# Passage from the second to the third layer of a four-layer graph network: adj low parts on VectorE, copies and masks earlier, dot-product sums spread out, adj loads ahead of weight loads

### What is the reference?

```
x = layernorm(x + L0(x, adj))
x = layernorm(x + L1(x, adj))
x = layernorm(x + L2(x, adj, adj))
x = layernorm(x + L3(x, adj))

L1:  h = x @ edge_w;  e = where(adj > 0, h @ h.T, -9e15)
     out = adj * (softmax(x @ node_w) * softmax(e, axis=1)) @ (x @ weight) + bias
L2:  gate_a = sigmoid([adj @ x, x] @ Wa.T + ba);  gate_b likewise with Wb, bb
     h = x @ W_sa
     e = where(adj != 0, exp(-leaky_relu(s_left[:, None] + s_right[None, :])), 0)
     x_a = (e / (sum(e) + 1e-5)) @ h;  x_b = adj @ (x @ W_gcnb) + b_gcnb
     out = sigmoid(gate_a * x_a + gate_b * x_b)
```

### What does the change do?

During the last tile of L1 and the first chunk of L2: the low parts of adj halves 0 to 3 go from GpSimd to VectorE; `copy_left(0)`, `leak` and `exponent_half` of half 0 go in between the last transposed copies; `masked_half(0, 0)` and the diagonals go earlier on VectorE; the `sum_dots` of the last three tiles are put apart in ScalarE's order; `adj_low(4)` and `adj_low(5)` go in front of `add_z`; the load of adj half 4 is issued ahead of L2's weights; `left_rows(3)` is issued by TensorE after `adj(0, 6)` rather than after `adj(0, 7)`, and `copy_left(3)` stands two slots later on ScalarE.

```diff
@@ -910,11 +910,15 @@
             exponent(NT - 1, 1)
             high(NT - 2, 3)
             sum_dots(act, NT - 4)
+            high(NT - 1, 0)
+            high(NT - 1, 1)
+            copy_left(act, 0)
+            leak(act, 0, 0)
+            high(NT - 1, 2)
+            exponent_half(act, 0, 0)
+            high(NT - 1, 3)
             high_half(act, 0, 0)
             high_half(act, 0, 1)
-            copy_left(act, 0)
-            for g in range(NU):
-                high(NT - 1, g)
 
         @parts.gpsimd
         def _(pool):
@@ -946,12 +950,8 @@
                 inverse_root(t, t % 2)
                 multiply(t)
             inverse_root(NT - 2, 0)
-            low_half(pool, 0, 0, raw_half(0))
+            inverse_root(NT - 1, 1)
             multiply(NT - 2)
-            low_half(pool, 0, 1, raw_half(1))
-            inverse_root(NT - 1, 1)
-            low_half(pool, 0, 2, raw_half(2))
-            low_half(pool, 0, 3, raw_half(3))
             multiply(NT - 1)
 
         @parts.vector
@@ -1042,6 +1042,8 @@
                     take_rows(t - 2, s)
                 if t < NT - 1:
                     mask_bias(t + 1, 1 - s, (t + 1) // 2)
+                else:
+                    left_diagonals(v, 0)
                 low(t - 1, 1 - s, 3)
                 weight_rows(t, s)
                 row_scale(t, s)
@@ -1082,18 +1084,23 @@
             steps.wait()
             for t in range(2, NT - 1):
                 tile(t)
-            left_diagonals(v, 0)
             tile(NT - 1)
+            low(NT - 1, 1, 0)
+            low(NT - 1, 1, 1)
             take_rows(NT - 2, 0)
-            for g in range(NU):
-                low(NT - 1, 1, g)
+            low(NT - 1, 1, 2)
+            left_diagonals(v, 1)
+            low(NT - 1, 1, 3)
+            masked_half(v, 0, 0)
+            low_half(v, 0, 0, raw_half(0))
+            left_diagonals(v, 2)
             normalise_tile(NT - 2, 0)
-            left_diagonals(v, 1)
-            left_diagonals(v, 2)
-            masked_half(v, 0, 0)
             split_low(v, 0, high2, features2)
+            low_half(v, 0, 1, raw_half(1))
             take_rows(NT - 1, 1)
             split_low(v, 1, high2, features2)
+            low_half(v, 0, 2, raw_half(2))
+            low_half(v, 0, 3, raw_half(3))
             normalise_tile(NT - 1, 1)
 
 
@@ -1183,13 +1190,13 @@
                     sp.wait_ge(att_masked, u - HS + 1)
                 sp.dma_start(raw_half(h), adj_halves[h, :, :, c * CW:c * CW + CW]).then_inc(half_loaded[h % HS], 16)
 
-            for h in range(HS):
+            for h in range(HS + 1):
                 load(0, h)
             sp.wait_ge(job_act, len(jobs))
             sp.wait_ge(logits_ready, NT)
             sp.wait_ge(rows_read1, NT)
             load_all(sp, plan, w2_loaded)
-            for h in range(HS, NH):
+            for h in range(HS + 1, NH):
                 load(0, h)
             for c in range(1, NC):
                 for h in range(NH):
@@ -1246,6 +1253,8 @@
 
         def split_high(act, q, normed, high):
             act.wait_ge(normed, TC * q + TC)
+            if normed is normed1:
+                act.wait_ge(summed, NT)
             t = slice(UJ * q, UJ * q + UJ)
             act.activation(UH[:, t, :], X[:, t, :], ACT.Copy).then_inc(high, 1)
 
@@ -1318,31 +1327,27 @@
                 act.wait_ge(mix_in, c + 1)
                 act.activation(RA[:, :, :], RA[:, :, :], ACT.Tanh, scale=0.5).then_inc(mix_tanh, 1)
 
-            leak(act, 0, 0)
-            sum_dots(act, NT - 3)
-            exponent_half(act, 0, 0)
-
-            act.wait_ge(summed, NT)
             split_high(act, 0, normed1, high2)
-            leak(act, 0, 1)
             split_high(act, 1, normed1, high2)
             high(0, 2)
+            leak(act, 0, 1)
+            high(0, 3)
             exponent_half(act, 0, 1)
             att_high_half(act, 0, 0)
-            high(0, 3)
+            sum_dots(act, NT - 3)
             split_high(act, 2, normed1, high2)
-            sum_dots(act, NT - 2)
             copy_left(act, 1)
             leak(act, 0, 2)
+            high(0, 4)
+            exponent_half(act, 0, 2)
             att_high_half(act, 0, 1)
-            exponent_half(act, 0, 2)
             split_high(act, 3, normed1, high2)
-            sum_dots(act, NT - 1)
+            sum_dots(act, NT - 2)
             copy_left(act, 2)
-            high(0, 4)
             leak(act, 0, 3)
+            high(0, 5)
+            exponent_half(act, 0, 3)
             att_high_half(act, 0, 2)
-            exponent_half(act, 0, 3)
 
             def slot(u):
 
@@ -1350,7 +1355,9 @@
                     leak(act, (u + 2) // NH, (u + 2) % NH)
                 if u >= 3:
                     att_high_half(act, u // NH, u % NH)
-                if u + 3 < NC * NH:
+                if u == 2:
+                    sum_dots(act, NT - 1)
+                elif u + 3 < NC * NH:
                     high((u + 3) // NH, (u + 3) % NH)
                 else:
                     high3_half(0, u + 3 - NC * NH)
@@ -1364,7 +1371,7 @@
                 if c and h == 2:
                     copy_e(c - 1)
                 slot(u)
-                if c == 0 and h == 4:
+                if c == 0 and h == 6:
                     copy_left(act, 3)
                 if c and h == NH - 2:
                     tanh_gates(c - 1)
@@ -1469,7 +1476,8 @@
             for h in range(4, NH):
                 att(0, h - 4)
                 adj(0, h)
-            left_rows(pe, 3)
+                if h == 6:
+                    left_rows(pe, 3)
             for h in range(4, NH):
                 att(0, h)
             pe.wait_ge(w2_split, 2)
@@ -1549,6 +1557,7 @@
         def masked_half(v, c, h):
 
             u = c * NH + h
+            v.wait_ge(half_loaded[h % HS], (c * 2 + h // HS) * 16 + 16)
             v.wait_ge(exps, u + 1)
             if u >= 2:
                 v.wait_ge(z_added, u - 1)
@@ -1635,16 +1644,15 @@
                 v.tensor_tensor(Zsum[:, :], Zacc[:, 0, :], Zacc[:, 1, :], ALU.add).then_inc(z_half, 1)
 
             masked_half(v, 0, 1)
+            split_low(v, 2, high2, features2)
+            att_low_half(v, 0, 0)
+            adj_low(4)
             add_z(0, 0)
-            att_low_half(v, 0, 0)
-            split_low(v, 2, high2, features2)
             masked_half(v, 0, 2)
+            split_low(v, 3, high2, features2)
+            att_low_half(v, 0, 1)
+            adj_low(5)
             add_z(0, 1)
-            att_low_half(v, 0, 1)
-            split_low(v, 3, high2, features2)
-            v.wait_ge(half_low, 4)
-            adj_low(4)
-            left_diagonals(v, 3)
 
             for u in range(3, NC * NH):
                 c, h = u // NH, u % NH
@@ -1653,7 +1661,11 @@
                 if h == 0:
                     fold_z(c - 1)
                 att_low_half(v, (u - 1) // NH, (u - 1) % NH)
-                adj_low(u + 2)
+                if u > 3:
+                    adj_low(u + 2)
+                if u == 4:
+                    v.wait_ge(dots_taken, 4 * NT)
+                    left_diagonals(v, 3)
                 if c == 0 and h == 5:
                     v.wait_ge(w2_loaded, N_W2)
                     split_weights(v, Wgcn_raw, GcnH[:, :, :], GcnL[:, :, :], w2_split)
```

### Where does the old version spend its time?

How to read it: one execution, slowest core, us unless ns; L and a number is a source line. 1 busy time by engine, 2 the same in 40 slices (tenths; PEclk the granted TensorE clock), 3 DMA queues, 4 the chain that set the end, 5 groups by cost and what they waited for, 6 DMA issues and landing times.

```text
span 713.0 us, 10393 instructions
## 1 busy us (share of the span) xinstructions
PE 654.9 (92%) x3936; PEld 576.9 (81%) x3936; DVE 576.8 (81%) x1030; ACT 381.8 (54%) x603; POOL 152.7 (21%) x148
## 2 busy tenths in 40 slices
PE   6689999999799999999887969999999999799994
PEld 5579999989799999999765758887887877588883
DVE  2475569879788899999979789799899889876673
ACT  2346563244447465665697498668668424233420
POOL 0002251124023333434384000000000025300000
PEclk9898999999999999999999999999999999999998
DMA  8866834000121313223232213213212262345500
GB/s 315 303 218 267 330 154 163 1 1 1 64 114 60 119 60 119 85 94 119 80 99 88 97 60 115 62 59 97 83 58 89 62 208 108 124 171 181 174 29 29
DMA packets 37632, 83.10 MB, mean 117 GB/s; under 512 B 3152, under 2 KB 9936, under 8 KB 34512
## 3 DMA queue, kind: packets, MB, share of 16 engines
q1 hardware_dynamic: 37584, 82.46, 33.6%
HBM read 80.35 MB, written 2.10 MB: 116 GB/s over the span
## 4 chain that ended last, share of the span: by engine, by line
PE 60%; DVE 28%; issue 6%; ACT 3%; POOL 2%; DMA 1%; POOLq 0%; DVEq 0%; SPq 0%; ACTq 0%
PE PS L160 12%; PE PS L476 11%; PE PS L810 8%; PE PS L1514 8%; PE PS L174 6%; PE PS L781 6%; PE PS L798 3%; PE PS L432 3%; DVE EL L1564 2%; DVE EM L1556 2%; DVE Zacc L1628 2%; DVE ring L974 2%; DVE ring L994 2%; DVE WL L985 2%; DVE TT L516 1%
## 5 line engine op out<-in xcount | busy, mean ns | idle before, releaser
L201 POOL TENSOR_TENSOR rstd<-rstd,mhalf 128x4 f32<-128x4 f32 x12 | 15.8, 1320 | 326.0 <-DVE rstd L196 326.0
L1225 DVE TENSOR_TENSOR ML<-ring,MH 128x1024 fp32r<-128x1024 f32 x54 | 65.8, 1221 | 18.1 <-ACT MH L1309 17.4
L876 ACT ACTIVATE WH<-PS 128x512 fp32r<-128x512 f32 x64 | 37.8, 593 | 73.8 <-PE PS L798 73.8
L810 PE MATMUL PS<-UH,WH 128*128 128x256 f32 x256 | 75.8, 296 | 0.8 <-DVE WL L985 0.8
L476 PE MATMUL PS<-UH,MH 128*128 128x256 f32 x256 | 73.9, 289 | 1.0 <-DVE UL L540 1.0
L476 PE MATMUL PS<-UL,MH 128*128 128x256 f32 x256 | 73.5, 287 | 0.0
L476 PE MATMUL PS<-UH,AL 128*128 128x256 f32 x256 | 73.4, 287 | 0.0
L810 PE MATMUL PS<-UH,WL 128*128 128x256 f32 x256 | 72.9, 285 | 0.0
L810 PE MATMUL PS<-UL,WH 128*128 128x256 f32 x256 | 72.8, 284 | 0.0
L1309 ACT ACTIVATE MH<-ring 128x1024 fp32r<-128x1024 f32 x32 | 33.8, 1059 | 54.3 <-PE PS L1514 45.5
L942 POOL TENSOR_TENSOR row_dots<-X,GW 128x256 f32<-128x256 f32 x64 | 50.6, 822 | 47.5 <-DVE X L1019 45.3
(11 more groups left out here) (192 smaller groups left out, 1934.8 us busy)
## 6 DMA issues: line engine op xcount, KB each, us to landing
ring<-adjT SPq DMA_DIRECT2D x20, 1024.0 KB, 5.2
ring<-adj SPq DMA_DIRECT2D x20, 1024.0 KB, 4.8
ring<-adjT SPq DMA_DIRECT2D x32, 512.0 KB, 3.7
A<-adjT SPq DMA_DIRECT2D x12, 1024.0 KB, 10.4
A<-adj SPq DMA_DIRECT2D x4, 1024.0 KB, 8.7
X<-x SPq DMA_DIRECT2D x4, 512.0 KB, 10.4
out<-X SPq DMA_DIRECT2D x4, 512.0 KB, 5.1
bias<-b SPq DMA_DIRECT2D x3, 128.0 KB, 4.6
```

What stands on the lines that cost most here:

```text
L810: last = pe.matmul(PS[:, 6 + t % 2, 0:D], w[:, jt, :], u[:, jt, :], start=(jt == 0 and n == 0), stop=(jt == NT - 1 and n == 2))
L876: act.activation(WH[:, UJ * g:UJ * g + UJ, :].rearrange("p t i -> p (t i)"), PS[:, 4 + g % 2, :], ACT.Copy).then_inc(turned_high, 1)
L1225: eng.tensor_tensor(ML2[:, h % HS, :, :], raw, MH2[:, h % HS, :, :].bitcast(F32), ALU.subtract).then_inc(half_low, 1)
```

### How fast was the old version?

| | |
|---|---|
| time, median of 3 | 717.99 us (717.81 to 718.23) |
| profiled execution, its own time | 714.98 us |
| span of its trace | 713.0 us |
| TensorE (PE) busy | 654.9 us, 92% |
| VectorE (DVE) busy | 576.8 us, 81% |
| ScalarE (ACT) busy | 381.8 us, 54% |
| GpSimd (POOL) busy | 152.7 us, 21% |
| mean granted TensorE clock | 0.978 |

### Did it help?

Run time went down by 1.5%.

| | before | changed |
|---|---|---|
| time, median of 4 | 718.00 us (717.81 to 718.23) | 706.65 us (705.18 to 707.92) |
| span of the trace | 713.0 us | 703.6 us |
| TensorE idle from 330 to 460 us | 16.5 us | 9.2 us |
| from GpSimd's dot products of tile 12 to the fold of the first chunk's sums | 79.68 us | 70.23 us |

The ratio is 0.9845, 95% interval 0.9821 to 0.9868: 11.35 us faster. The last row is the yardstick of this document. Its first end is the start of `multiply(12)` on GpSimd (row_dots), which lies ahead of every edit; its second is the start of `fold_z(0)` on VectorE (Zsum), behind every edit. It leaves out what varies elsewhere in the program. Its difference is 9.45 us, and behind the fold both traces run on alike: 713.0 - 422.31 = 290.7 us and 703.6 - 412.77 = 290.8 us to the end.

What follows compares the result with a forecast made beforehand. The prediction took TensorE to bound the kernel nearly everywhere, so only its idle time could be won. 5 us for the later gap and 2.5 us for order made 7.5 us: from 717.99 to 710.5 us, range 705.5 to 716.0.

Steps and rivals of the forecast that it cites:

- the later gap, 5 us: Stall at the fourth left row's copy, 410 to 430 us: issuing the row one product earlier gains 5 us.
- moving the low parts is about even in VectorE's time: Earlier gaps: four low parts add 4.9 us to VectorE, take about 9.7 us off GpSimd; about even for VectorE.
- 2.5 us for the better order: Earlier gaps: first adj products no longer kept behind the root and the normalisation, 2.5 us gained.
- TensorE idle and its lower clock as a ceiling of 18 us: From 330 to 460 us: TensorE's 16.5 us idle plus 1.7 us of lower clock cap gain at some 18 us.
- no loss later: Behind the passage: no loss, as TensorE goes on where VectorE hands over; VectorE may take some back in the first chunk.
- The rival: First chunk: VectorE sets the pace, the stall moves to the late dot-product sums, 720.0 us; slower at 0.08.

### Why was the prediction right in direction and range, and where its sizes were off?

Forecast were 710.5 us, 7.5 us faster, within 705.5 to 716.0; measured were 706.65 us, 11.35 us faster.

**The main cause.** The passage goes at VectorE's pace, and the change took away time in which VectorE stood idle. The measure is the stretch from GpSimd's dot products of row tile 12 (of 16) in the second layer to VectorE's fold of the sums of the third layer's first chunk; it holds every edit. It shrank from 79.68 to 70.23 us, by 9.45 us: VectorE's idle time in it fell from 11.29 to 2.84 us, its busy time from 68.39 to 67.39 us. Two parts of the change did this, and they overlap.

The first is the fourth left row. In the kernel before TensorE issued it behind the eighth adj product, ScalarE stood 10.4 us at its copy, and VectorE stood 6.34 us behind ScalarE; in the code the copy is first read for the fourth chunk, and its PSUM bank is first needed again in the second. With that row alone issued one product earlier and its copy two slots later the stretch shrank by 6.43 us, and the kernel took 710.72 us beside 715.81.

The second is the rest of the change: the four low parts moved from GpSimd, where they slowed VectorE, to VectorE itself, together with a new order on ScalarE and VectorE. With all of it but the left row the stretch shrank by 6.69 us, and the kernel took 708.95 us beside 715.81. Each part alone is worth 6.4 to 6.7 us; behind the other one the left row brings 2.8 us and the rest 3.0 us.

**The step "the later gap, 5 us".** The mechanism was right and the size near. By the trace the term is 6.4 us alone; by the times it is 5.1 us, with an interval (3.5 to 7.6 us) that holds both. The prediction looked at TensorE's idle time there, 5.4 us; VectorE set the pace, and its idle time of 6.34 us is the number that came back. The step missed that the parts overlap: with the left row put back into the changed kernel VectorE waited only 2.69 us, as TensorE came to the row 6.7 us sooner and VectorE to its wait 3.0 us sooner.

**The step "moving the low parts is about even in VectorE's time".** Wrong. With the four low parts back on GpSimd and all else as changed VectorE was busy 4.1 us longer, and the stretch was 3.9 us longer (711.57 us beside 715.81 before): three steps of VectorE grew by 8.6 us beside GpSimd's low parts, against 4.6 us that the move puts onto VectorE. In the old order the same move took 2.9 us off VectorE's busy time. The net of the whole change, 1.0 us less, looks like "about even" only because the new order puts more of VectorE's work beside GpSimd's: with the low parts left on GpSimd it added 3.15 us of busy time to the kernel with the left row moved (four diagonals alone took 5.12 us there, 0.87 us in the changed kernel).

**The step "2.5 us for the better order".** Mis-sized, and not a term of its own. The order with the move brings 3.0 us on top of the left row, but 6.7 us without it; that 2.5 lies near 3.0 is luck, since the prediction did not say that the parts overlap. The first steps of the order alone, at the end of the second layer, gave no gain (716.13 us beside 715.81). Left row and move without the new order made the stretch 2.4 us longer than the left row alone, as ScalarE stood 7.1 us for the last tile's dot products and VectorE 5.9 us behind it. Left row and new order without the move gave 74.15 us, 0.9 us longer than the left row alone, a difference between two single traces. So neither piece shows a gain on top of the left row, and both together 3.0 us. Which piece of the order matters most was not taken apart; the 7.1 us wait points to the last `sum_dots`, which the change puts behind the adj copies.

**The step "TensorE idle and its lower clock as a ceiling of 18 us".** It held as a ceiling, though TensorE did not set the pace here. From 330 to 460 us 9.2 us of its idle time remain of 16.5. In the stretch its idle time fell by 7.3 us, and its busy time for the same 326 recorded matmuls fell from 65.37 to 63.21 us, while the mean granted clock in it rose from 0.98 to 1.00. Over the whole trace the mean clock is 0.977 after 0.978, and a window at 0.83 is still there.

**The step "no loss later".** It held: 290.7 and 290.8 us from the fold to the end.

**The rival** (the stall moves to the late sums that the last diagonals wait for, 720 us, a time that the prediction does not work out) did not come: the last `sum_dots` starts at 383.99 us, the diagonals at 393.42 us without a wait.

**What stays open.** Of the 11.35 us between the medians the traces place 9.45 in the passage. The kernel before stood at 718.0, 715.8 and 717.0 us in three comparisons, and the changed one beside the last at 707.16, 9.9 us apart (ratio 0.9859, 0.9838 to 0.9881). The traced execution of the kernel before took 714.98 us, 3.0 us under its median, that of the changed one 705.40 us, 1.25 us under its own; the other 1.8 us are this difference. I take it for spread from one execution to the next: two traces of the changed kernel, 703.6 and 706.0 us, agree to 0.02 us in the stretch and differ by 2.4 us ahead of it. No trace of the kernel before at 718 us exists to show the same there. Of the left row's two edits no run shows which is needed: in the changed kernel the row is made at 396.9 us and its copy starts at 404.99 us. The earlier load of the fifth adj half was not tested alone either; no engine's wait in the kernel before from 340 to 430 us ends on a load.

### What carries over to other kernels?

When TensorE has gaps, first ask which engine sets the pace there, and price a stall by what it costs that engine, not by TensorE's idle time. Do not add up two such prices: here 6.4 and 6.7 us alone made 9.45 us together. An instruction that nobody needs soon (the fourth left row) is dear when an engine that runs in order waits for it in the middle of work that is needed at once: compare where a result is awaited with where it is first read. Moving work between two engines that slow each other can win or lose, depending on what else waits for the slowed one, so move the waits behind its results in the same step.

### What did the runs show of the hardware?

VectorE and GpSimd hold each other up, and the amount can be close to the other's whole instruction. VectorE's normalisation of 128 x 256 takes 0.41 us alone and 2.47 to 2.50 us beside a GpSimd subtraction of 2.4 us; its 128 x 1024 `masked_half` takes 1.22 us alone and 3.4 us. The Trainium skill, "SBUF — State Buffer", section "Who interferes with whom", says that the two share a pair of ports, for which VectorE's instructions in a two-port mode or with two inputs in SBUF contend, and that whoever issues first holds the pair for its whole instruction while the other is fully blocked; these rows agree.

I had not expected the size the other way. With the left row moved and the low parts on VectorE but the order as before, one GpSimd dot product of 128 x 256, 0.7 us at its shortest in that run, took 9.0 us (373.90 to 382.90 us) while VectorE ran eight instructions back to back, each at its usual length, and ended 0.6 us after VectorE's last one. An off-path engine was starved until the busy one had a gap, and that came back to the path through ScalarE. It does not always go so: in the changed kernel four such dot products took 6.52 us from 369.81 us on, 1.5 to 1.7 us each, while VectorE had no gap over 0.1 us either; there VectorE's 128 x 1024 instructions took up to 1.76 us in place of 1.22. No run shows what decides between the two.
